# Cross attention with heads of 8: the weighted sums taken three chunks at a time instead of two, a third pair of buffers for the exponentials, and split queries kept in the tensor of the outputs

## The chip, the cores and the metric

The kernel runs on one core of one Trainium2 chip. The metric is the device time of one execution in microseconds; the time before is the median of 3 runs, and one execution was taken by the hardware profiler. All times below are of that core. Five engines work side by side, each in the order of its own program: PE (TensorE; PEld is its loading of weights), DVE (VectorE), ACT (ScalarE), POOL (GpSimd) and SP (which issues the transfers). They wait for one another through semaphores only.

## The reference, cut to what matters

Four decoder layers run one after the other on `x` (8 batches, 100 tokens, 128 columns) with a context of 8 x 1444 rows of 96 columns. Layers 0, 2 and 3 have a cross attention with 16 heads of 8 columns, and these three are what is changed. In the last layer, as in the two others but for masks, biases and the layer norm:

```python
q = (h @ q_w + q_b).reshape(B, T, H, HD).transpose(0, 2, 1, 3)
k = (enc @ k_w + k_b).reshape(B, S, H, HD).transpose(0, 2, 1, 3)
v = (enc @ v_w + v_b).reshape(B, S, H, HD).transpose(0, 2, 1, 3)
attn = jnp.einsum('bhtd,bhsd->bhts', q, k) * scale
attn = jnp.where(enc_mask[:, None, None, :], neg, attn)
attn = jax.nn.softmax(attn, axis=-1)
ca = jnp.einsum('bhts,bhsd->bhtd', attn, v).transpose(0, 2, 1, 3).reshape(B, T, C)
x = x + ca @ out_w + out_b
```

Here `B` = 8, `T` = 100 queries, `H` = 16 heads, `HD` = 8 and `S` = 1444 keys. Layer 1 has heads of 64 and other code, which stays as it is.

## The kernel before, in words

Each of the three cross attentions is a software pipeline over the batches (`pipeline`, L729): a loop of ten iterations, i = -1 to 8. An iteration works on three batches at once. In a full one (i = 1 to 6) it

- prepares batch i+1: keys (`pe_key`, L484, four pieces) and values (`pe_value`, L503, three pieces) are projected by PE, copied out of PSUM by ACT (L495, L516), the keys' low halves are made by DVE (L500), SP copies both halves into `Kcat`, and POOL spreads the split queries from `QR` over masked blocks, `Qbd` (L689), with the last 16 queries apart in `Qleft` (L684);
- finds the maxima of batch i: 39 *units* (`pe_unit8`, L458), each a product of 128 queries with 482 keys into one of three PSUM banks (L477; the last three units are four small products, L480), which DVE reduces (L670). From the maxima come row shifts: transposed on PE (L561, L562), split by DVE into `nmTh` and `nmTl` (L657, L659), and copied into two rows of `Qbd` by SP (L727);
- makes the output of batch i-1: 48 *score products* ST (L569), four for each of the 12 chunks of keys, numbered k = 4c + g. Each writes 400 columns into one of three PSUM banks; ACT takes the exponential (L635) into an SBUF buffer for P (`pt_of`, L601), and the *weighted sums* PV (`pe_pv8`, L605, L612) multiply P of one chunk by the values: 8 products of 200 columns, on four 32-column tiles of the array at once, which the trace counts as 16.

The order on PE is written out by hand in `pe_iter8` (L537), in 39 steps s. A step does a key or value piece where one is due, one unit, and one or two ST (the 48 are spread over steps 0 to 32). After ST number k with g = 1 at an even chunk c from 2 on (k = 9, 17, 25, 33, 41) it does the PV of the two chunks before, 32 counted products in a row; the last two chunks follow at step 34. I call such a run of PV a block: 6 in an iteration. Steps 30 to 38 hold the first 9 units of the next batch, the transposes (s = 33), the last PV block (s = 34), the sums of the rows of P (L589, s = 36) and, spread over partitions, their inverses (L596, s = 38). I call steps 0 to 32 the score stretch and the rest the tail. ACT copies the finished PV bank into `osb` (L640) once all 12 chunks are in; DVE inverts the sums (L663) and writes the batch's columns of `O8` (L674), which is another name for the tensor `YS`.

An ST waits until the exponential three numbers back has been taken (L568, bank free). ACT waits, before the first exponential of a chunk, until PV of the chunk that last held its buffer is done (L633); there are four buffers, two in `PT` and two in `PT2`. PV of a chunk waits for its four exponentials (L607).

The queries of all batches are made before the pipeline (`qr_pe`, `qr_act`, `qr_dve`): DVE rounds one of four groups of heads into `QR` (L425) and forms its low half in the same place (L428). POOL's part of an iteration (L677) waits for the last ST of the batch whose `Qbd` it overwrites. In layer 3 (n = 2) it also issues a transfer of the mask.

Of the kernel before, what the change touches and what calls it, by code (L numbers as in the profile page):

```python
# [29 lines left out]
N = B * S  # L30
# [43 lines left out]
def build(nc, xT_d, ctxT_d, ctxN_d, w0_d, w2_d, w3_d, wf_d, ff1_d, ff2_d, bias_d, const_d, tmask_d, cmask_d, out_d):  # L74
    with ExitStack() as ctx:
        def sb(name, shape, dt=F32, scope=ctx):
            return scope.enter_context(nc.sbuf_tensor(name, shape, dt))
# [3 lines left out]
        def sem(name):  # L81
            if name not in names:
                names[name] = ctx.enter_context(nc.semaphore(name))
            return names[name]
# [15 lines left out]
        def bcol(name, rows=128):  # L100
            return bias[0:rows, BI[name]:BI[name] + 1]
# [21 lines left out]
        VW = 8 * 17  # L123
        Vaug = [sb(f"Vaug{p}", [128, NT * VW + 16], F32, e8c) for p in range(3)]
        Qbd = [sb(f"Qbd{p}", [128, 4, GQ], F32R, e8c) for p in range(3)]
        QR = sb("QR", [128, 4, N], F32R, e8c)
        osb = sb("osb", [128, GQ], F32, e8c)
        Qleft = [sb(f"Qleft{p}", [128, 320], F32R, e8c) for p in range(3)]
        rec = sb("rec", [S, 4, 4], F32, e8c)
# [3 lines left out]
        nmTh8 = sb("nmTh8", [4, GQ], F32R, e8c)  # L133
        nmTl8 = sb("nmTl8", [4, GQ], F32R, e8c)
        PT2 = sb("PT2", [128, 2, HQ], F32, e8c)
        e8c.close()
        e8s = ExitStack()
        self8b = self_buffers("8", e8s)
# [266 lines left out]
                taken(ins, name) if a else ins.then_inc(sem("x_half"), 1)  # L405


        def qr_pe(pe, n, src, first, second):
            for g in range(4):
                dense(pe, f"qr{n}_{g}", [(wcol(n, "qr", g), src)], first=first, second=second)  # L410
                prep0(pe, n, 3 + g)
# [10 lines left out]
        def qr_dve(dve, n):  # L422
            for g in range(4):
                gone(dve, f"qr{n}_{g}")
                dve.tensor_copy(QR[:, g, :], qf[g % 2]).then_inc(sem("qr_high"), 1)  # L425
                dve.wait_ge(sem("qr_high"), 4 * n + g + 1)

                dve.scalar_tensor_tensor(QR[:, g, :], QR[:, g, :].bitcast(F32), bcol("negsel"), qf[g % 2],  # L428
                                         ALU.mult, ALU.add).then_inc(sem("qr_split"), 1)
                prep0(dve, n, 3 + g)  # L430

# [105 lines left out]
        def pe_iter8(pe, n, i, r, prep, mxs, out):  # L537
            gp, gm, go = 2 + B * n + i, 1 + B * n + i, B * n + i
            pp, pm, po = (r + 1) % 3, r, (r - 1) % 3
            peeled = isinstance(i, int)  # L540
            if out:
                wait(pe, "mrow_loaded8", go, 32)
            for s in range(UNITS):
                if prep and s in KP and not (peeled and i == -1):
                    k = KP.index(s)
                    if k == 0:
                        wait(pe, "v_copied", gp, 0)
                        wait(pe, "nm_split8", gm, 0)
                        if i >= 1:
                            wait(pe, "on8", go, 0)  # L550
                    pe_key(pe, n, gp, k, 3)
                if prep and s in VP and not (peeled and i == -1):
                    pe_value(pe, n, gp, VP.index(s), 3)
                if mxs and s == TURN:
                    wait(pe, "nm_ready8", gm, 2)
                    if prep:
                        wait(pe, "v_copied", gp, 4)
                    if out:
                        wait(pe, "on8", go, 0)
                    for j in range(3):  # L560
                        pe.transpose(PS[0:4, 3, 128 * j:128 * j + 128], nm8[:, j:12:3], ident)  # L561
                    pe.matmul(PS[0:4, 3, 384:GQ], nmleft[:, :], left16, start=True, stop=True).then_inc(sem("nmT8"), 1)  # L562
                for u, g, ru in units(s, gm, gp, pm, pp, prep, mxs):
                    pe_unit8(pe, n, u, g, ru, peeled and i == -1, peeled and i == 0)
                if out:
                    for k in st_of(s):
                        c, g = k // 4, k % 4
                        wait(pe, "exp8", go, k - 2)  # L568
                        pe.matmul(PS[0:TC[c], 4 + k % 3, 0:GQ], Kcat[po][:, g, TO[c]:TO[c] + TC[c]],  # L569
                                  Qbd[po][:, g, :], start=True, stop=True).then_inc(sem("st8"), 1)  # L570
                        if g == 1 and c >= 2 and c % 2 == 0:
                            pe_pv8(pe, go, po, c - 2)
                            pe_pv8(pe, go, po, c - 1)
                        if i == B and k % 8 == 7 and 16 <= k < 48:
                            if k == 23:
                                tile_free(pe, OUT8[n])
                                wait(pe, "max_read8", B * (n + 1), UNITS)
                            dense_part(pe, OUT8[n], out_terms(n), 0, k // 8 - 2, k // 8 - 1)
                    if s == ST_STEPS + 1:
                        pe_pv8(pe, go, po, NT - 2)  # L580
                        pe_pv8(pe, go, po, NT - 1)
                    if s == RECIP - 1:
                        wait(pe, "pv_copied8", go, 1)
                        if mxs:
                            wait(pe, "nm_split8", gm, 1)
                        else:
                            wait(pe, "on8", go, 0)
                        for e in range(4):
                            last = pe.matmul(PS[0:S, 3, GQ + 4 * e:GQ + 4 * e + 4], osb[:, S * e:S * (e + 1)], sumrow,  # L589
                                             start=True, stop=True)  # L590
                        last.then_inc(sem("sums8"), 1)
                    if s == RECIP + 1:
                        wait(pe, "rec8", go, 1)
                        for e in range(4):
                            for j in range(4):
                                last = pe.matmul(PS[32 * j:32 * j + 32, 3, S * e:S * (e + 1)],  # L596
                                                 rec[:, e, j:j + 1].broadcast_to([S, 32]), ident[0:S, 0:S],
                                                 start=True, stop=True, skip_group_check=True)
                        last.then_inc(sem("bcast8"), 1)

        def pt_of(c):  # L601

            return (PT2 if c // 2 % 2 else PT)[:, c % 2, :]

        def pe_pv8(pe, go, po, c):  # L605

# [11 lines left out]
        def act_iter8(act, n, i, r, prep, mxs, out):  # L618
            gp, go = 2 + B * n + i, B * n + i
            pp = (r + 1) % 3  # L620
            for s in range(UNITS):
                if prep and s - 1 in KP and not (isinstance(i, int) and i == -1):
                    act_key(act, gp, KP.index(s - 1), 3)
                if prep and s - 1 in VP and not (isinstance(i, int) and i == -1):
                    k = VP.index(s - 1)
                    if k == 0 and (not isinstance(i, int) or i >= 1):
                        wait(act, "pv8", gp - 3, NT)
                    act_value(act, gp, pp, k, 3)
                if out:
                    for k in st_of(s):  # L630
                        c, g = k // 4, k % 4
                        if g == 0:
                            wait(act, "pv8", go, c - c % 2 - 2)  # L633
                        wait(act, "st8", go, k + 1)
                        act.activation(pt_of(c)[0:TC[c], GQ * g:GQ * (g + 1)], PS[0:TC[c], 4 + k % 3, 0:GQ],  # L635
                                       ACT.Exp, scale=S8).then_inc(sem("exp8"), 1)
            if out:
                wait(act, "pv8", go, NT)
                wait(act, "on8", go, 0)
                act.activation(osb[:, :], PS[:, 7, 0:GQ], ACT.Copy).then_inc(sem("pv_copied8"), 1)  # L640
# [36 lines left out]
        def pool_iter8(pool, n, i, r, prep, mxs, out):  # L677
            gp = 2 + B * n + i
            pp = (r + 1) % 3
            if prep:  # L680
                if not isinstance(i, int) or i >= 1:
                    wait(pool, "st8", gp - 3, 4 * NT)
                    settle(pool)
                pool.tensor_tensor(Qleft[pp][:, :].rearrange("p (g e) -> p g e", e=80)[:, :, 0:16],  # L684
                                   QR[:, :, bass.ds((i + 1) * S + 84, 16)].bitcast(F32),
                                   mask4[:, 3:4].unsqueeze(2).broadcast_to([128, 4, 16]), ALU.mult)\
                    .then_inc(sem("qbd_built"), 1)
                for g in range(4):
                    pool.tensor_tensor(Qbd[pp][:, g, :].rearrange("p (j q) -> p j q", j=4),  # L689
                                       QR[:, g, cols(i + 1)].bitcast(F32).unsqueeze(1).broadcast_to([128, 4, S]),  # L690
                                       mask4.unsqueeze(2).broadcast_to([128, 4, S]), ALU.mult)\
                        .then_inc(sem("qbd_built"), 1)
                if n == 2:
# [949 lines left out]
```

## Time and profile before

| what | value |
|---|---|
| median of 3 runs | 2246.67 us (2244.6 to 2251.06) |
| profiled execution, own time | 2248.16 us |
| its span, first to last instruction | 2246.3 us |
| mean granted clock of TensorE | 0.97 of 2.4 GHz |
| busy share: PE, PEld, DVE, ACT, POOL | 94%, 67%, 58%, 53%, 17% |
| transfers | 89.92 MB, mean 40 GB/s |

The span is what the profile's rows add up to; the time of the execution holds 1.9 us more around it. An engine's busy share is an average over stages with different limits. Matmuls are pipelined and their ends are modelled, so PE's share alone does not tell how much of its time a shorter program would give back; the distance between starts does. The chain of waits is followed back from the last instruction: what lies on it set the end. In a row of the timeline the first two numbers are the start and the length in us of a run of like instructions, and what stands in brackets at the end is the idle time of the engine before it and what ended it.

### The profile page before, as it was taken

How to read it: one execution, taken by the hardware profiler on the slowest of the kernel's cores; microseconds unless marked ns; L12 is line 12 of the kernel's file. 1: busy time of each engine (PE TensorE's matmuls, PEld its weight loads, DVE VectorE, ACT ScalarE, POOL GpSimd, SP SyncE). 2: the span in 40 equal slices, each digit the busy share in tenths (PEclk: the TensorE clock that was granted, in tenths of full speed). 3: DMA queues.
4: the chain of work that ended last, by engine and by line, in shares of the span. 5: the costliest groups of instructions: out<-in, count | busy, mean ns of one | idle time of the engine just before them, and what ended most of it. 6: DMA issues, size and time to landing. Idle time of an engine off the chain costs nothing.

```text
span 2246.3 us, 38773 instructions
## 1 busy us (share of the span) xinstructions
PE 2114.3 (94%) x15128; PEld 1495.6 (67%) x15128; DVE 1309.0 (58%) x2373; ACT 1191.6 (53%) x3220; POOL 384.4 (17%) x300
## 2 busy tenths in 40 slices
PE   6999999899899999999999988999999988999998
PEld 4666665555677777777765666666656666666665
DVE  5676761252577777777752656766723556666651
ACT  1456565471566666666642624565650631655654
POOL 5000100031221212121101650101000652001000
PEclk9999999999999999999999988999999998999999
DMA  3424211101000000000001024233100004242210
GB/s 91 92 51 91 61 41 39 52 1 31 21 22 12 11 22 22 12 21 1 1 1 49 1 60 98 53 70 81 41 2 32 1 21 91 51 100 53 64 28 8
DMA packets 21076, 89.92 MB, mean 40 GB/s; under 512 B 5882, under 2 KB 6686, under 8 KB 20510
## 3 DMA queue, kind: packets, MB, share of 16 engines
q1 hardware_dynamic: 20638, 87.25, 15.9%
q8 instruction: 121, 1.98, 0.4%
q14 instruction: 61, 0.50, 0.1%
q0 software_dynamic: 256, 0.19, 0.0%
HBM read 33.33 MB, written 0.41 MB: 15 GB/s over the span
## 4 chain that ended last, share of the span: by engine, by line
PE 76%; DVE 10%; ACT 6%; DMA 3%; issue 2%; SPq 1%; POOL 1%; ACTq 0%; DVEq 0%; POOLq 0%
PE PS L569 10%; PE PS L304 9%; PE PS L1045 9%; PE PS L1063 9%; PE PS L612 9%; PE PS L1030 6%; PE PS L477 5%; DVE mx L670 4%; ACT PT L635 3%; PE PS L328 3%; PE PS L508 3%; PE PS L489 3%; PE PS L480 2%; PE PS L755 2%; PE PS L775 1%
## 5 line engine op out<-in xcount | busy, mean ns | idle before, releaser
L670 DVE TENSOR_REDUCE mx<-PS 128x1 f32<-128x482 f32 (+1 forms) x936 | 562.4, 648 | 266.5 <-PE PS L477 170.4
L635 ACT ACTIVATE PT<-PS 128x400 f32<-128x400 f32 (+1 forms) x1152 | 503.5, 517 | 332.4 <-PE PS L569 331.9
L569 PE MATMUL PS<-Qbd,Kcat 128*128 128x400 f32 (+1 forms) x1152 | 403.4, 390 | 20.3 <-ACT PT L635 17.0
L477 PE MATMUL PS<-Kcat,Qbd 128*128 128x482 f32 (+1 forms) x864 | 368.2, 443 | 18.3 <-DMA Kcat<-kl 9.1
L569 PEld LDWEIGHTS PS<-Qbd,Kcat 128*128 128x128 f32 (+1 forms) x1152 | 213.5, 187 | 159.0 <-ACT PT L635 111.5
L1118 DVE TENSOR_REDUCE mx<-PS 128x1 f32<-128x482 f32 (+3 forms) x312 | 205.3, 658 | 151.6 <-PE PS L1045 150.9
L1086 ACT ACTIVATE P<-PS,shift 128x482 f32<-128x482 f32 (+1 forms) x288 | 189.4, 658 | 75.6 <-DVE shift L1122 75.6
L612 PE MATMUL PS<-PT,Vaug 128*32 128x200 f32 (+1 forms) x4608 | 227.8, 338 | 0.0
L1093 ACT ACTIVATE Ph<-PS 128x512 fp32r<-128x512 f32 (+4 forms) x312 | 178.9, 576 | 86.2 <-PE PS L1030 85.9
L1127 DVE TENSOR_TENSOR Pl<-PS,Ph 128x512 fp32r<-128x512 f32 (+4 forms) x312 | 205.3, 660 | 10.2 <-ACT Ph L1093 9.4
L477 PEld LDWEIGHTS PS<-Kcat,Qbd 128*128 128x128 f32 x864 | 164.5, 195 | 64.5 <-issue 24.9
L1063 PE MATMUL PS<-Ph,nhl 128*96 128x512 f32 (+1 forms) x576 | 182.6, 398 | 2.8 <-DVE Pl L1127 2.3
L612 PEld LDWEIGHTS PS<-PT,Vaug 128*32 128x32 f32 (+1 forms) x4608 | 135.4, 110 | 71.0 <-ACT PT L635 25.5
L1030 PE MATMUL PS<-const,P 128*128 128x128 f32 (+1 forms) x1152 | 173.0, 272 | 0.0
L1030 PEld LDWEIGHTS PS<-const,P 128*128 128x128 f32 (+1 forms) x1152 | 139.8, 137 | 43.4
L328 PEld LDWEIGHTS PS<-const 128*128 128x128 f32 x852 | 121.6, 206 | 54.5 <-DVE mx L670 18.6
L328 PE MATMUL PS<-const 128*128 128x112 f32 x852 | 136.5, 298 | 17.2 <-DVE BIG L840 4.0
L1045 PE MATMUL PS<-ch,Qh 96*128 96x482 f32 (+3 forms) x312 | 144.2, 462 | 4.2 <-ACT P L1086 4.2
L852 ACT ACTIVATE Pe<-PS,smx 100x100 f32<-100x100 f32 x384 | 125.9, 390 | 23.4 <-DVE srec L834 22.8
L684 POOL TENSOR_TENSOR Qleft<-QR,const 128x64 fp32r<-128x64 f32 x24 | 7.0, 291 | 682.3 <-PE PS L569 647.1
L1045 PE MATMUL PS<-ch,Ql 96*128 96x482 f32 (+3 forms) x312 | 118.5, 380 | 0.0
L1045 PE MATMUL PS<-cl,Qh 96*128 96x482 f32 (+3 forms) x312 | 118.5, 380 | 0.0
(155 smaller groups left out, 2921.4 us busy)
## 6 DMA issues: line engine op xcount, KB each, us to landing
Kcat<-kh SPq DMA_DIRECT2D x192, 180.5 KB, 3.8
Kcat<-kl SPq DMA_DIRECT2D x96, 180.5 KB, 5.1
ctxT<-in_ctxT SPq DMA_DIRECT2D x24, 541.5 KB, 4.2
raw<-in_ctxN SPq DMA_DIRECT2D x8, 576.0 KB, 3.6
raw<-in_ctxT SPq DMA_DIRECT2D x8, 541.5 KB, 4.2
WF<-in_wf SPq DMA_DIRECT2D x1, 4096.0 KB, 12.3
W<-in_w SPq DMA_DIRECT2D x1, 2688.0 KB, 9.0
W<-in_w SPq DMA_DIRECT2D x1, 1664.0 KB, 7.9
```

The source lines that it names most:

```text
L304: ins = pe.matmul(dst, lhsT, part, start=(i == 0), stop=(i == len(terms) - 1))
L328: pe.matmul(PS[:, bank, 0:112], ident, const[:, 0:112], start=True, stop=True, skip_group_check=True)
L477: last = pe.matmul(out, Qbd[r][:, t // 3, q0:q0 + 128], Kcat[r][:, t // 3, part], start=True, stop=True)
L569: pe.matmul(PS[0:TC[c], 4 + k % 3, 0:GQ], Kcat[po][:, g, TO[c]:TO[c] + TC[c]], Qbd[po][:, g, :], start=True, stop=True).then_inc(sem("st8" ...
L612: last = pe.matmul(PS[32 * j:32 * j + 32, 7, 2 * S * s:2 * S * (s + 1)], Vaug[po][0:TC[c], VW * c + 17 * pr:VW * c + 17 * pr + 32], pt_of( ...
L635: act.activation(pt_of(c)[0:TC[c], GQ * g:GQ * (g + 1)], PS[0:TC[c], 4 + k % 3, 0:GQ], ACT.Exp, scale=S8).then_inc(sem("exp8"), 1)
L670: dve.tensor_reduce(mx8[0:rows, u // 3, u % 3:u % 3 + 1], PS[0:rows, u % 3, 0:MC[u % 3]], AX.X, ALU.max).then_inc(sem("max_read8"), 1)
L1030: last = pe.transpose(PS[0:TC[c], 4 + u % 2, at + 128 * j:at + 128 * j + r], p1_of(bb, 4 * g + j)[0:r, TO[c]:TO[c] + TC[c]], ident[0:r, 0:r])
L1045: last = pe.matmul(PS[0:rows1(i), bank1(b, s), 0:MC[s % 3]], ql[:, g % 2, q], cc[p][:, part1(s % 3)], start=(a == 0), stop=(a == 2))
L1063: last = pe.matmul(PS[0:C, 6 + g % 2, 0:width1(g)], n[bb % 2][0:TC[c], c, :], x_[0:TC[c], u % 2, at:at + width1(g)], start=(c == 0 and a = ...
L1118: dve.tensor_reduce(mx1[0:r, i, s % 3:s % 3 + 1], PS[0:r, bank1(b, s), 0:MC[s % 3]], AX.X, ALU.max)\
L1127: last = dve.tensor_tensor(Pl[0:rows, u % 2, lo:hi], PS[0:rows, 4 + u % 2, lo:hi], Ph[0:rows, u % 2, lo:hi].bitcast(F32), ALU.subtract)
```

## The change

PV is done in blocks of three chunks, after ST number k = 13, 25 and 37, and at step 34 for the last three: 4 blocks in an iteration. P has six buffers, the two of `PT3` added; ACT's wait before a chunk's first exponential names the chunk six back. The tensor `QR` is gone; its four groups lie in the four quarters of `YS`, turned by one, so that the fourth group lies in the first quarter, which is the source `y` of the queries in layer 3. Because of the turn POOL builds `Qleft` with two instructions where one was.

```diff
-        QR = sb("QR", [128, 4, N], F32R, e8c)
...
         PT2 = sb("PT2", [128, 2, HQ], F32, e8c)
+        PT3 = sb("PT3", [128, 2, HQ], F32, e8c)
...
+        def QR(g):
+
+            return YS[:, (g + 1) % 4, :]
+
...
-                dve.tensor_copy(QR[:, g, :], qf[g % 2]).then_inc(sem("qr_high"), 1)
+                dve.tensor_copy(QR(g).bitcast(F32R), qf[g % 2]).then_inc(sem("qr_high"), 1)
                 dve.wait_ge(sem("qr_high"), 4 * n + g + 1)
 
-                dve.scalar_tensor_tensor(QR[:, g, :], QR[:, g, :].bitcast(F32), bcol("negsel"), qf[g % 2],
+                dve.scalar_tensor_tensor(QR(g).bitcast(F32R), QR(g), bcol("negsel"), qf[g % 2],
                                          ALU.mult, ALU.add).then_inc(sem("qr_split"), 1)
...
-                        if g == 1 and c >= 2 and c % 2 == 0:
-                            pe_pv8(pe, go, po, c - 2)
-                            pe_pv8(pe, go, po, c - 1)
+                        if g == 1 and c >= 3 and c % 3 == 0:
+                            for c3 in range(c - 3, c):
+                                pe_pv8(pe, go, po, c3)
...
                     if s == ST_STEPS + 1:
-                        pe_pv8(pe, go, po, NT - 2)
-                        pe_pv8(pe, go, po, NT - 1)
+                        for c3 in range(NT - 3, NT):
+                            pe_pv8(pe, go, po, c3)
...
-            return (PT2 if c // 2 % 2 else PT)[:, c % 2, :]
+            return (PT, PT2, PT3)[c // 2 % 3][:, c % 2, :]
...
-                            wait(act, "pv8", go, c - c % 2 - 2)
+                            wait(act, "pv8", go, c - 5)
...
-                pool.tensor_tensor(Qleft[pp][:, :].rearrange("p (g e) -> p g e", e=80)[:, :, 0:16],
-                                   QR[:, :, bass.ds((i + 1) * S + 84, 16)].bitcast(F32),
-                                   mask4[:, 3:4].unsqueeze(2).broadcast_to([128, 4, 16]), ALU.mult)\
+                left = Qleft[pp][:, :].rearrange("p (g e) -> p g e", e=80)[:, :, 0:16]
+                at = bass.ds((i + 1) * S + 84, 16)
+                pool.tensor_tensor(left[:, 3:4, :], YS[:, 0:1, at], mask4[:, 3:4].unsqueeze(2).broadcast_to([128, 1, 16]), ALU.mult)
+                pool.tensor_tensor(left[:, 0:3, :], YS[:, 1:4, at], mask4[:, 3:4].unsqueeze(2).broadcast_to([128, 3, 16]), ALU.mult)\
                     .then_inc(sem("qbd_built"), 1)
                 for g in range(4):
                     pool.tensor_tensor(Qbd[pp][:, g, :].rearrange("p (j q) -> p j q", j=4),
-                                       QR[:, g, cols(i + 1)].bitcast(F32).unsqueeze(1).broadcast_to([128, 4, S]),
+                                       QR(g)[:, cols(i + 1)].unsqueeze(1).broadcast_to([128, 4, S]),
                                        mask4.unsqueeze(2).broadcast_to([128, 4, S]), ALU.mult)\
                         .then_inc(sem("qbd_built"), 1)
```

## Rows read from the trace of the kernel before

**Rows 1.** The page: busy times of the engines, and the chain by engine.

```profile
PE 2114.3 (94%) x15128; PEld 1495.6 (67%) x15128; DVE 1309.0 (58%) x2373; ACT 1191.6 (53%) x3220; POOL 384.4 (17%) x300
...
PE 76%; DVE 10%; ACT 6%; DMA 3%; issue 2%; SPq 1%; POOL 1%; ACTq 0%; DVEq 0%; POOLq 0%
```

**Rows 2.** The chain of waits: the same point of iterations, two per layer.

```profile
192.72 1.70 DVE mx L670 x3
...
313.46 1.70 DVE mx L670 x3
...
1491.33 1.70 DVE mx L670 x3
...
1612.07 1.70 DVE mx L670 x3
...
1987.25 2.49 DMA Qbd<-nmTl
...
2110.38 2.78 DMA Qbd<-nmTl
```

**Rows 3.** Busy time by stretch: an iteration, its score stretch, layer 0's last iteration.

```profile
core 0: us, PE busy (x) PEld busy (x) DVE busy (x) ACT busy (x) POOL busy (x), PEclk, DMA share, GB/s
192.72:232.96 40.24, 39.35 (x366) 27.12 (x366) 27.20 (x51) 24.01 (x58) 3.55 (x6) 1.00 0.32 71
195.50:230.40 34.90, 34.07 (x291) 23.76 (x287) 21.89 (x40) 23.08 (x56) 0.13 (x1) 1.00 0.36 81
...
346.21:378.89 32.68, 29.66 (x296) 17.11 (x288) 0.83 (x2) 21.24 (x50) 0.00 (x0) 0.95 0.01 2
```

**Rows 4.** Timeline of PE in one iteration: block, wait late in the stretch, tail.

```profile
205.81 0.53 PE L569 MATMUL PS<-Qbd,Kcat 128*128 128x400 f32 x2
206.27 1.56 PE L612 MATMUL PS<-PT,Vaug 128*32 128x200 f32 x32
207.76 0.48 PE L477 MATMUL PS<-Kcat,Qbd 128*128 128x482 f32 x1
208.08 0.34 PE L569 MATMUL PS<-Qbd,Kcat 128*128 128x400 f32 x1
208.26 0.38 PE L477 MATMUL PS<-Kcat,Qbd 128*128 128x482 f32 x1
208.48 0.53 PE L569 MATMUL PS<-Qbd,Kcat 128*128 128x400 f32 x2
...
221.93 0.85 PE L569 MATMUL PS<-Qbd,Kcat 128*128 128x400 f32 x2 [0.22 <-ACT PT L635]
...
231.22 1.57 PE L612 MATMUL PS<-PT,Vaug 82*32 82x200 f32 x32
232.72 0.70 PE L477 MATMUL PS<-Kcat,Qbd 128*128 128x480 f32 x2
```

**Rows 5.** The same timeline in narrow windows: last ST, second and last PV rounds.

```profile
205.99 0.35 PE L569 MATMUL PS<-Qbd,Kcat 128*128 128x400 f32 x1
...
206.47 0.52 PE L612 MATMUL PS<-PT,Vaug 128*32 128x200 f32 x8
...
207.48 0.35 PE L612 MATMUL PS<-PT,Vaug 128*32 128x200 f32 x4
```

**Rows 6.** Timeline of ACT in the same iteration.

```profile
208.46 1.70 ACT L635 ACTIVATE PT<-PS 128x400 f32<-128x400 f32 x4 [0.95 <-PE PS L569]
...
220.49 0.50 ACT L635 ACTIVATE PT<-PS 128x400 f32<-128x400 f32 x1 [2.33 <-PE PS L569]
```

**Rows 7.** The chain of waits in that iteration's tail.

```profile
232.96 1.70 DVE mx L670 x3
234.65 0.18 DVE rec L663
```

**Rows 8.** What PE waited for in an iteration of layer 3: total, times, longest.

```profile
PE PS L477 <- DMA Qbd<-nmTl: 0.7, 1, 0.7
```

**Rows 9.** Groups of instructions on POOL: Qbd and Qleft.

```profile
L689 POOL TENSOR_TENSOR Qbd<-QR,const 128x400 fp32r<-128x400 f32 x96 | 78.8, 850 | 0.0
L684 POOL TENSOR_TENSOR Qleft<-QR,const 128x64 fp32r<-128x64 f32 x24 | 7.0, 291 | 682.3 <-PE PS L569 647.1 <-DVE QR L428 35.2
```

## The prediction, made before the changed kernel ran

> **What bounds the kernel now.** I read the page first, then the chain of waits, then the busy times of single stretches and last the timelines of PE and ACT in one iteration. The page says that PE is busy 94% of the span and that 76% of the chain that ended last is PE's own work [rows 1]. That is an average, so I look at the three cross attentions alone. The chain passes the same point of successive iterations at 192.72 and 313.46 us in layer 0, three iterations apart, which is 40.25 us each; at 1491.33 and 1612.07 in layer 2, again 40.25; at 1987.25 and 2110.38 in layer 3, 41.04 [rows 2]. There are 6 full iterations in each layer, and two more (i = 7 and 8) that make outputs with less beside them.
>
> Within one full iteration PE is busy 39.35 of 40.24 us, ACT 24.01 and DVE 27.20 [rows 3]. So PE sets the pace as long as it has something to do, and what a shorter PE program gives back is read from distances between starts. The score stretch takes 34.90 us, and ACT is busy 23.08 of it. In the tail it is DVE that ends last: the chain there runs along three reductions in 1.70 us, and then the reciprocal [rows 7]. In layer 3 PE also waits 0.7 us in each iteration for the rows that SP copies into `Qbd` [rows 8], which is nearly all of the 0.8 us by which its iterations are longer.
>
> **The change, part by part.**
>
> *Two blocks fewer.* Take the block of 206.27 us. The last ST before it starts at 205.99 [rows 5]; ST and unit follow one another after 0.18 us where nothing interferes (208.08 to 208.26), unit and ST after 0.22 (208.26 to 208.48) [rows 4]. So PE would have been free for the next product at 206.17. The unit behind the block starts at 207.76 and takes 0.32 instead of 0.22 until its successor starts [rows 4], so the block has taken 207.76 - 206.17 + 0.10 = 1.69 us of PE. The block is 8 rounds of four tiles; between the second round (206.47) and the last (207.48) lie six of them, 0.168 us each [rows 5]. Eight rounds are 1.35 us. The remaining 0.34 us is the price of going into the 32-column tiles and out again. It is paid per block and not per chunk, so a third chunk costs 4 x 0.168 = 0.67 us and no more. Six blocks become four: -0.68 us per iteration, and over 24 output iterations 48 x 0.34 = -16.3 us at most.
>
> By the Trainium skill's pages "TensorEngine Tiling (Array Packing)", Key Properties, and "TensorE: Matmul & The Clock Gate", Part 2, a change of tiling mode drains the array, and a drain is some 128 cycles. An estimate from these pages, at 2.4 GHz and twice per block, is 0.11 us, and the 48 blocks would then be worth 5.1 us and not 16.3. The row disagrees: it shows 0.34, and I go by the row.
>
> *One chunk moves into the tail.* Before, 10 chunks are done in the score stretch and 2 behind it; after, 9 and 3. The stretch loses another 0.67 us. In the tail DVE covers a part. At 232.96 it has one reduction ready, 0.57 us (a third of 1.70) [rows 7], so it is busy to 233.53; the unit that it needs next starts at the end of the block, 232.72 [rows 4], which becomes 233.39, and with 0.48 us for a product after a block [rows 4] is there at 233.87. DVE loses 0.35 us and all behind it comes that much later. Cover gone, it would be the whole 0.67; nothing is the other bound. In layer 3 this 0.35 lies under the 0.7 us for which PE waits for the transfer anyway [rows 8], whose source is made from work ahead of the block, so I take nothing there.
>
> *ACT's waits.* PE waits for exponentials at a few places of an iteration. One late in the stretch costs 0.22 idle and a pair of ST of 0.85 instead of 0.53 us, together 0.5 [rows 4]: ACT had stood idle 2.33 us behind the block at k = 33 and then has a copy of values to make as well [rows 6]. No block stands at k = 33 after the change, so this 0.5 goes. Against it each of the three longer blocks in the stretch lets ACT run dry for longer, since only three banks of scores are ready ahead of it. ACT idles 0.95 us behind a block of two [rows 6], so some 1.6 behind one of three. I take 0.1 us per block for what PE feels of it, near nothing, because ACT has 11.8 us to spare in the stretch [rows 3]; the bounds are nothing and the full 0.67. Net: -0.2 us per iteration, between -0.5 and +1.5.
>
> *ACT's wait for a buffer* (L633) names an older chunk. PE does PV in order and ahead of the ST that ACT waits for next, so that wait never ends last, before or after; queued behind it are only the exponentials that need this ST. Zero, covered by the ST wait itself.
>
> *Queries in `YS`.* DVE's two instructions per group keep shape and type, no semaphore is added, and an output's columns are written only two iterations after its queries were read. Zero. POOL gains an instruction: from 850 ns for 400 columns and 291 for 64 [rows 9] a column costs 1.66 ns and an instruction 0.185 us before its first column, so 0.19 us per batch. Where it stands at the start of a layer, ahead of the first unit, I count it in full, 3 x 0.19 = +0.6 us. In the loop it is hidden: POOL works 3.55 of 40.24 us [rows 3] on blocks that are needed some 30 steps later.
>
> *Iterations 7 and 8* have no units in the tail, so nothing covers the moved chunk, and its 0.67 cancels what the stretch loses. Two switches remain, -0.68; but in layer 0's last iteration PE is idle 32.68 - 29.66 = 3.0 us [rows 3], waiting in turn with ACT. I take half, -0.34.
>
> **The sum.** Layers 0 and 2: 12 x (-0.68 - 0.67 - 0.2 + 0.35) = -14.4. Layer 3: 6 x (-0.68 - 0.67 - 0.2) = -9.3. Last iterations: 6 x -0.34 = -2.0. POOL: +0.6. Together -25.1 us. The profiled execution took 2248.16 us by its own time, of which its span is 2246.3; I expect 2223 against it. The median of the runs is 1.5 us lower, 2246.67, so I predict 2221.5.
>
> **The rivals.**
>
> *ACT hands its idle time on (slower).* Mechanism: behind a three-chunk block ACT starts dry, and each of the three blocks in the stretch makes PE wait the full 0.67 us at the next ST. Then 2.0 us come back per iteration: 12 x 0.8 + 6 x 0.45 + 6 x 1.67 + 0.6, about +23 us, 2269. For it: the 0.5 us wait above is of this kind, and ACT's copies stand among the exponentials. Against it: behind a block it is ACT that waits for PE, 0.95 and 2.33 us, and not PE for ACT [rows 6]. The gain is gone when about 0.35 us per block is handed on (25 us over 72 blocks), and it is slower by more than 0.3% from 0.44.
>
> *The same at half strength (no change).* About 0.35 us per block: 2246.
>
> *The switch is cheaper than it looks (smaller gain).* Only the gap from 206.17 to the block's first product at 206.27 [rows 4], 0.10 us, would belong to the switch; the rest would be work that a longer block pays elsewhere, such as its first and last round running in less company. Then 48 x 0.24 = 11.5 us are lost from the gain: 2233. By the Trainium skill's drain ("TensorE: Matmul & The Clock Gate", Part 2), an estimated 0.11 us per block, the time would come out close by.
>
> **How the numbers follow.** The forecast has a chance of 0.75; the cheaper switch 0.10; ACT at half strength 0.07; ACT in full 0.08. With ACT's waits at -0.5 or at +0.2 and the tail covered wholly or not at all, the forecast's own range is 2211 to 2231. To hold 8 in 10 the range takes in the cheaper switch and part of the half-strength case: 2211 to 2244. A measurement of this kernel tells 0.3%, 6.7 us, from no change. Faster by more than that are the first two cases and a little of the third, 0.85; within it 0.06; slower 0.09.
>
> **What would show it.** Right: PE's weighted sums stand in runs of 48 counted products, 2.2 us from the first start to the next other product; layers 0 and 2 have iterations of about 39.05 us and layer 3 of 39.5; PE's wait for `Qbd` in layer 3 falls by half; DVE waits some 0.35 us in the tail of layers 0 and 2; POOL has two short rows for `Qleft`. Wrong: iterations of 40 us or more; new waits of PE for ACT at the first ST's behind a block; a block of three that takes 2.5 us or more; the reciprocal of the tail more than 0.5 us later behind DVE's last split than before.

## The result, and the profile after

The changed kernel takes 2230.4 us (median of 5 runs, 2224.05 to 2231.07) against 2246.67 (5 runs, 2242.36 to 2251.06): a ratio of 0.9924, with a 95% interval of 0.9906 to 0.9942. That is 16.3 us faster; 25.1 were forecast, and the range of 2211 to 2244 holds the result. The profiled executions, 2230.4 us with a span of 2228.5 and 2248.16 with 2246.3, differ by 17.8 us.

The page of the changed kernel, busy times and chain by engine, which answer to [rows 1]:

```profile
PE 2100.0 (94%) x15128; PEld 1505.2 (68%) x15128; DVE 1310.9 (59%) x2373; ACT 1188.9 (53%) x3220; POOL 388.2 (17%) x324
...
PE 80%; DVE 6%; ACT 5%; DMA 3%; issue 2%; POOL 1%; SPq 1%; ACTq 0%; POOLq 0%; DVEq 0%
```

PE is busy for 14.3 us less. The chain has moved from DVE (10% to 6%) to PE (76% to 80%), which the tail will explain. (Lines of code after stand four lower than before: ST is L573, a unit L481, PV L616.) The chain of waits gives the iterations, as in [rows 2]; the first two rows are the same product of layer 0, three iterations apart, the last two the transfer of layer 3, two apart:

```profile
191.12 0.82 PE PS L600 x32
...
308.86 0.82 PE PS L600 x32
...
2012.50 3.04 DMA Qbd<-nmTl
...
2092.08 3.06 DMA Qbd<-nmTl
```

Layer 0 went from 40.25 to 39.25 us an iteration (117.74 / 3), and layer 2, whose points stand at 1482.80 and 1600.51, to 39.24; layer 3 went from 41.04 to 39.79 (79.58 / 2). The transfer on layer 3's chain, 2.49 and 2.78 us in [rows 2], is now 3.04 to 3.06. The same copy in layer 0, in the kernel before:

```profile
71.04 1.81 DMA Qbd<-nmTl
```

It was longer in layer 3 already before the change; experiment 5 shows by what.

PE's timeline of one iteration of layer 0, the changed kernel (start, length, what, idle time before it):

```profile
198.79 2.24 PE L616 MATMUL PS<-PT,Vaug 128*32 128x200 f32 x48
200.96 0.49 PE L481 MATMUL PS<-Kcat,Qbd 128*128 128x482 f32 x1
201.29 0.34 PE L573 MATMUL PS<-Qbd,Kcat 128*128 128x400 f32 x1
201.47 0.38 PE L481 MATMUL PS<-Kcat,Qbd 128*128 128x482 f32 x1
...
213.56 0.45 PE L573 MATMUL PS<-Qbd,Kcat 128*128 128x400 f32 x1 [0.43 <-ACT PT L639]
...
226.06 2.25 PE L616 MATMUL PS<-PT,Vaug 128*32 128x200 f32 x48
228.24 0.70 PE L481 MATMUL PS<-Kcat,Qbd 128*128 128x480 f32 x2
228.93 0.87 PE L593 MATMUL PS<-const,osb 128*100 128x4 f32 x8
229.66 0.69 PE L481 MATMUL PS<-Kcat,Qbd 128*128 128x482 f32 x2
230.27 0.89 PE L600 MATMUL PS<-const,rec 100*32 100x100 f32 x32
```

And the last three of these rows in the kernel before, which [rows 4] did not hold:

```profile
233.41 0.87 PE L589 MATMUL PS<-const,osb 128*100 128x4 f32 x8
234.14 0.69 PE L477 MATMUL PS<-Kcat,Qbd 128*128 128x482 f32 x2
234.87 0.89 PE L596 MATMUL PS<-const,rec 100*32 100x100 f32 x32
```

The blocks are runs of 48, 2.17 us from first start to the next other product (198.79 to 200.96). From the start of the tail's block to the product with the inverses the tail took 234.87 - 231.22 = 3.65 us before [rows 4] and takes 230.27 - 226.06 = 4.21 now, 0.56 more. The rest of the iteration took 40.25 - 3.65 = 36.60 and takes 39.24 - 4.21 = 35.03, 1.57 less.

The sum of the profiled executions, by distances between the ends of successive outputs (L678): ten iterations of layers 0 and 2 give 10.2 us, five of layer 3 7.4, the three first iterations (from the first finished split `nmTl` on) 3.7 and the three of i = 7 1.0, together 22.4. One of the five of layer 3 took 42.18 us before, the other four 40.84 to 41.22, so about 1 us of the 7.4 is that one's. The iterations i = 8 cost 0.9 more, the starts of the layers 0.5 (layer 3's 1.6 more, the other two 1.1 less), the end of the program 3.1. What is left, 17.8, is the difference of the two executions (before rounding, 22.39 less 4.55).

### The profile page after: what moved, and what is told of

Its sections match the earlier page's. It is cut to its first block, busy times and chain, and to the rows that moved or that the text cites. A ratio compares the mean times of both kernels' runs of the same rounds, so it can differ in the third digit from the quotient of the medians.

```text
span 2228.5 us, 38797 instructions
## 1 busy us (share of the span) xinstructions
PE 2100.0 (94%) x15128; PEld 1505.2 (68%) x15128; DVE 1310.9 (59%) x2373; ACT 1188.9 (53%) x3220; POOL 388.2 (17%) x324
## 4 chain that ended last, share of the span: by engine, by line
PE 80%; DVE 6%; ACT 5%; DMA 3%; issue 2%; POOL 1%; SPq 1%; ACTq 0%; POOLq 0%; DVEq 0%
PE PS L573 10%; PE PS L304 10%; PE PS L1050 9%; PE PS L1068 9%; PE PS L616 9%; PE PS L481 7%; PE PS L1035 6%; PE PS L328 3%; PE PS L493 3%; PE PS L484 2%; ACT PT L639 2%; PE PS L512 2%; PE PS L760 2%; DVE mx L674 2%; PE PS L780 1%
## 5 line engine op out<-in xcount | busy, mean ns | idle before, releaser
L573 PE MATMUL PS<-Qbd,Kcat 128*128 128x400 f32 (+1 forms) x1152 | 393.9, 385 | 16.2 <-ACT PT L639 13.1
L481 PE MATMUL PS<-Kcat,Qbd 128*128 128x482 f32 (+1 forms) x864 | 372.5, 448 | 23.3 <-DMA Kcat<-kl 9.1
L573 PEld LDWEIGHTS PS<-Qbd,Kcat 128*128 128x128 f32 (+1 forms) x1152 | 213.2, 186 | 137.1 <-ACT PT L639 96.7
L616 PE MATMUL PS<-PT,Vaug 128*32 128x200 f32 (+1 forms) x4608 | 217.7, 337 | 0.0
L481 PEld LDWEIGHTS PS<-Kcat,Qbd 128*128 128x128 f32 x864 | 164.5, 195 | 78.3 <-issue 32.3
L1132 DVE TENSOR_TENSOR Pl<-PS,Ph 128x512 fp32r<-128x512 f32 (+4 forms) x312 | 205.3, 660 | 10.2 <-ACT Ph L1098 9.5
L616 PEld LDWEIGHTS PS<-PT,Vaug 128*32 128x32 f32 (+1 forms) x4608 | 140.5, 110 | 62.1 <-issue 12.3
L857 ACT ACTIVATE Pe<-PS,smx 100x100 f32<-100x100 f32 x384 | 126.0, 384 | 23.4 <-DVE srec L839 22.4
L690 POOL TENSOR_TENSOR Qleft<-YS,const 128x16 fp32r<-128x16 f32 x24 | 5.1, 214 | 659.5 <-PE PS L573 626.0
```

Of the source, the lines that this page charges most:

```text
L481: last = pe.matmul(out, Qbd[r][:, t // 3, q0:q0 + 128], Kcat[r][:, t // 3, part], start=True, stop=True)
L616: last = pe.matmul(PS[32 * j:32 * j + 32, 7, 2 * S * s:2 * S * (s + 1)], Vaug[po][0:TC[c], VW * c + 17 * pr:VW * c + 17 * pr + 32], pt_of( ...
L1132: last = dve.tensor_tensor(Pl[0:rows, u % 2, lo:hi], PS[0:rows, 4 + u % 2, lo:hi], Ph[0:rows, u % 2, lo:hi].bitcast(F32), ALU.subtract)
```

## The experiments

The theory is the prediction's: two switches into the 32-column tiles less, a chunk moved into the tail, some of ACT's waits gone. The rivals: the blocks' price is something else, and ACT hands idle time on. Experiments 1 to 4 had one set of runs of the kernel before (median of 13: 2248.67), 5 to 7 another (7 runs: 2245.9).

**1. Only the blocks undone.** Six buffers, queries in `YS`, but blocks of two.

```diff
-                        if g == 1 and c >= 3 and c % 3 == 0:
-                            for c3 in range(c - 3, c):
+                        if g == 1 and c >= 2 and c % 2 == 0:
+                            for c3 in range(c - 2, c):
...
-                        for c3 in range(NT - 3, NT):
+                        for c3 in range(NT - 2, NT):
```

> The changed kernel with the weighted sums back in blocks of two; six buffers, queries in YS and POOL's two instructions for Qleft stay. Switch theory (the whole gain is from two blocks fewer, each worth 0.34 us of PE, and one chunk out of the score stretch): iterations of layers 0 and 2 go back from 39.24 to 40.25 us and the time to about 2247 us, as before the change or up to 2 us above it for the starts of the layers. Rival (part of the gain comes from the two more buffers or from the queries' place): iterations stay at 39.5 us or below, 2235 us or less.

2248.1 us (10 runs), ratio 0.9999, interval 0.998 to 1.0018. The chain of waits at two points of layer 0, and what PE waited for in one iteration of layer 3:

```profile
190.90 0.89 PE PS L600 x32
...
311.75 0.89 PE PS L600 x32
```

```profile
PE PS L481 <- DMA Qbd<-nmTl: 1.1, 1, 1.1
```

An iteration is 120.85 / 3 = 40.28 us, the old value: the gain is the blocks' alone. Without them the rest of the change costs something in layer 3, where PE waits 1.1 us for the transfer and not 0.7 [rows 8] and iterations are mostly 41.4 us long. So that part is not free there; experiment 5 asks why.

**2. Blocks of one** (the same edit with 1: twelve blocks).

> The changed kernel with every chunk a block of its own, 12 per iteration. Switch theory: against the kernel before six blocks more at 0.34 us, 2.04 us, and one chunk goes from the tail into the score stretch, which costs 0.1 net: iterations of 42.4 us in layers 0 and 2. Rival (ACT's idle time behind a block is what PE pays for, 0.67 us per chunk of block length): shorter blocks let ACT run dry less, and iterations stay at 40.7 us or fall below 40.25.

2265.72 us, one run. Busy times of an iteration of layer 0, and a block of one in PE's timeline:

```profile
195.36:236.51 41.15, 40.20 (x365) 26.72 (x366) 27.46 (x50) 24.67 (x57) 3.69 (x6) 1.00 0.31 69
```

```profile
230.06 0.89 PE L616 MATMUL PS<-PT,Vaug 82*32 82x200 f32 x16
230.88 0.49 PE L481 MATMUL PS<-Kcat,Qbd 128*128 128x482 f32 x1
```

41.15 lies between the two expectations. To see why, I added up the distances between PE's starts in layer 0, as a mean of four iterations. Undisturbed, the next start follows 0.18 us after an ST and 0.217 after a unit, and a chunk of PV takes 0.672. What a block takes beyond its chunks (on the way in, on the way out and at its successor) I call the blocks' part; what other starts behind ST's and units are late, the scores' part. The blocks' part goes from 2.34 us before to 4.95 here (0.44 of it a wait for an exponential), the scores' part from 4.34 to 2.11, and the rest of the iteration, pieces and tail, gets 0.52 longer; together that is the 0.9. More switches cost what they should, about 0.4 us each; with shorter blocks the ST's and units are less late, which fits an ACT that keeps up. Both effects are there, with opposite signs.

**3. Blocks of four** (the same edit with 4: three blocks).

> The changed kernel with three blocks of four chunks, the last in the tail. Switch theory alone: one block fewer, 0.34 us, and one more chunk out of the stretch into the tail, where DVE is idle already and covers nothing: 39.24 - 0.34 = 38.9 us per iteration of layers 0 and 2. Rival (ACT runs dry behind a long block and PE then waits for it): each of the two blocks in the stretch lasts 0.67 us longer with no more scores in hand, and iterations take 39.7 us or more, with new waits of PE for ACT at the score products behind a block.

2236.49 us, one run. An iteration of layer 0 by busy times, and PE's and ACT's timelines in it:

```profile
192.76:232.69 39.93, 39.00 (x370) 27.42 (x373) 27.11 (x50) 23.67 (x57) 3.69 (x6) 1.00 0.32 71
```

```profile
213.84 0.45 PE L573 MATMUL PS<-Qbd,Kcat 128*128 128x400 f32 x1 [0.43 <-ACT PT L639]
...
220.11 0.85 PE L573 MATMUL PS<-Qbd,Kcat 128*128 128x400 f32 x2 [0.21 <-ACT PT L639]
...
227.75 2.92 PE L616 MATMUL PS<-PT,Vaug 128*32 128x200 f32 x64
230.60 0.69 PE L481 MATMUL PS<-Kcat,Qbd 128*128 128x480 f32 x2
```

```profile
218.67 0.50 ACT L639 ACTIVATE PT<-PS 128x400 f32<-128x400 f32 x1 [3.69 <-PE PS L573]
```

Here the rival holds: 39.93 and not less than 39.24. ACT runs dry for up to 3.69 us behind a block, and the scores' part is 5.28 us, 1.0 more than with blocks of three (4.31). Of this the waits that the profile names are 0.6 us in all against 0.4; the rest shows only as longer distances between starts. The blocks' part fell by 0.40, the pieces took 0.1 more, and the iteration is 0.69 longer. Three chunks beat one, two and four.

**4. The tail back to two chunks** (blocks of 3, 3, 3, 1 and 2: one more switch).

```diff
+                        if k == 45:
+                            pe_pv8(pe, go, po, 9)
...
-                        for c3 in range(NT - 3, NT):
+                        for c3 in range(NT - 2, NT):
```

> The changed kernel with chunk 9 taken out of the tail's block and done as a block of one behind score product 45: blocks of 3, 3, 3, 1 and 2. Tail theory (a chunk in the tail's block costs 0.56 us there): from the start of the tail's block to the first product that spreads the inverses 3.65 us again instead of 4.21, and in the score stretch 0.67 for the chunk and 0.34 for one more block: 39.24 - 0.56 + 1.01 = 39.7 us per iteration of layers 0 and 2. Rival (the tail is set by the transfer of the shifts or by ACT's copy, not by the block's length): the tail stays at 4.2 us and iterations take 40.2 us.

2231.35 us (4 runs), ratio 0.9922, interval 0.9895 to 0.9949. The chain of waits, two points of layer 0 and two of layer 3, three iterations apart each:

```profile
185.40 0.33 PE PS L565 x3
...
303.62 0.33 PE PS L565 x3
...
2012.24 0.33 PE PS L565 x3
...
2130.40 0.33 PE PS L565 x3
```

39.41 us (118.22 / 3) in layer 0, 0.17 more than after, and 39.39 (118.16 / 3) in layer 3, 0.40 less. It came out better than both expectations. From the start of the tail's block to the product with the inverses it takes 3.53 us and not the 3.65 expected, so the chunk's whole 0.68 left the tail: PE's 0.12 us of idle time there, which the kernel before had, did not come back. In the stretch the chunk costs its 0.67, the fifth block 0.25, and the scores' part is 0.09 smaller. The sum for all of them, layer 0, in us:

| | before | after | blocks of one | blocks of four | this one |
|---|---|---|---|---|---|
| blocks in an iteration | 6 | 4 | 12 | 3 | 5 |
| blocks' part | 2.34 | 1.59 | 4.95 | 1.19 | 1.84 |
| scores' part | 4.34 | 4.31 | 2.11 | 5.28 | 4.22 |
| pieces and tail | 6.87 | 6.66 | 7.39 | 6.77 | 6.66 |
| iteration | 40.25 | 39.24 | 41.13 | 39.92 | 39.40 |

In layer 3 PE no longer waits for the transfer; the next experiment shows why.

**5. POOL issues the mask's transfer first.** In layer 3 POOL makes `Qleft`, then `Qbd`, then issues the mask's transfer. Experiment 1 left the split of `Qleft` as the suspect. POOL's timeline in layer 3, the kernel before and then after:

```profile
1983.81 0.28 POOL L684 TENSOR_TENSOR Qleft<-QR,const 128x64 fp32r<-128x64 f32 x1 [38.14 <-PE PS L569]
...
1987.29 0.55 POOL L697 DMA_DIRECT2D Kcat<-in_cmask  x1
```

```profile
2009.05 0.21 POOL L690 TENSOR_TENSOR Qleft<-YS,const 128x16 fp32r<-128x16 f32 x1 [35.62 <-PE PS L573]
2009.23 0.26 POOL L691 TENSOR_TENSOR Qleft<-YS,const 128x48 fp32r<-128x48 f32 x1
...
2012.69 0.55 POOL L702 DMA_DIRECT2D Kcat<-in_cmask  x1
```

The mask is issued 3.64 us after POOL's first instruction, 3.48 before. In the trace's records of transfers for this iteration its packets ran from 2.20 to 2.67 us after the split `nmTl` had ended (2.06 to 2.51 before), and the last packet of SP's copy of the row shifts ended at 2.67 instead of 2.28: the copy's end stands with the mask's. What PE waits for, the copy's landing, came 3.82 us after the split and not 3.47. The edit takes the mask out of that place:

```diff
+                if n == 2:
...
+                    pool.dma_start(Kcat[pp][98:99, :, :], cmask_d[bass.ds(i + 1, 1), :, :].bitcast(U8))\
+                        .then_inc(sem("mask_loaded"), 16)
                 left = Qleft[pp][:, :].rearrange("p (g e) -> p g e", e=80)[:, :, 0:16]
...
-                if n == 2:
...
-                    pool.dma_start(Kcat[pp][98:99, :, :], cmask_d[bass.ds(i + 1, 1), :, :].bitcast(U8))\
-                        .then_inc(sem("mask_loaded"), 16)
```

> The changed kernel with POOL's transfer of the mask in layer 3 issued ahead of Qleft and Qbd and not behind them. Collision theory (POOL's second instruction for Qleft moves the mask's packets from 2.06 to 2.20 us behind DVE's last split, and they hold up the end of the rows that SP copies into Qbd, from 2.28 to 2.67): the mask is through before the rows start, PE no longer waits for them in layer 3, and its iterations take 39.24 us as in the other layers instead of 39.80; the layer's first unit, which waits for the mask, starts some 2 us earlier. Together 5 us less than the changed kernel, about 2225 us. Rival (the rows land late in layer 3 because of POOL's writes or of the other queue's state, not because of the mask's packets): iterations of layer 3 stay at 39.8 us.

2225.17 us (4 runs), ratio 0.9907, interval 0.9888 to 0.9926. What PE waited for in an iteration of layer 3, first the changed kernel, then this one:

```profile
PE PS L481 <- DMA Qbd<-nmTl: 0.5, 1, 0.5
...
```

```profile
PE PS L573 <- ACT PT L639: 0.4, 1, 0.4
```

The wait is gone; layer 3's iterations are 39.18 to 39.29 us, those of the other layers. The shift rows' packets now end at 2.28 as before, and they land at 2.57. That is earlier than in the kernel before, and the other traces fit: where the mask's packets start 2.06 us after the split (the kernel before), the rows land at 3.26 to 3.54; at 2.20 (the changed kernel) at 3.81 to 3.83; at 2.43 (experiments 2 and 4), or with no mask near, at about 2.57. Two iterations are an exception, one each of experiments 3 and 6: the mask's packets start at 2.21 to 2.22 there and the rows land at 2.60 and 2.62; the one of experiment 6 takes 39.22 us where its neighbours take 39.72 to 39.86. So by these landings the mask held up the rows in layer 3 before the change too, and the 0.7 us of [rows 8] were its price. That speaks against the rival as well: in experiments 2 and 4 POOL still writes `Qleft` and `Qbd` first, and the rows are in time.

The start of layer 3 changed as well. In the changed kernel POOL stands still ahead of the first mask transfer; the kernel before, then after:

```profile
1862.41 0.67 POOL L697 DMA_DIRECT2D Kcat<-in_cmask  x1
```

```profile
1852.36 0.67 POOL L702 DMA_DIRECT2D Kcat<-in_cmask  x1 [2.82 <-issue]
```

The profile shows nothing that POOL waited for in these 2.82 us, and why they came with the change stays open. From DVE's last split of the queries the layer's first unit, which needs the mask, starts after 7.10 us in the kernel before, 9.36 in the changed one and 7.03 here; the first finished split `nmTl` comes after 42.55, 44.96 and 44.24 us. The interval overlaps the changed kernel's, so the whole time alone does not tell the two apart; the iterations do.

**6. Products with constants in iteration 7's tail.** The last iterations differ between the traces with the granted clock. Busy times of the changed kernel, layers 0, 2 and 3's last iteration (i = 8), then the first two's beginning and a piece of the program's end; the columns are those of [rows 3], and the number behind POOL's is the granted clock:

```profile
340.10:372.96 32.86, 30.55 (x288) 18.28 (x288) 0.83 (x2) 20.75 (x50) 0.00 (x0) 0.90 0.01 1
1631.70:1665.90 34.20, 32.15 (x288) 19.18 (x288) 0.83 (x2) 20.80 (x50) 0.00 (x0) 0.85 0.01 2
2164.90:2196.30 31.40, 29.12 (x288) 16.84 (x288) 0.83 (x2) 20.26 (x50) 0.00 (x0) 1.00 0.01 2
...
343.00:350.00 7.00, 6.71 (x36) 4.20 (x39) 0.00 (x0) 5.90 (x14) 0.00 (x0) 0.51 0.00 1
1633.40:1643.60 10.20, 10.20 (x80) 6.35 (x74) 0.57 (x1) 6.15 (x14) 0.00 (x0) 0.50 0.01 2
...
2199.00:2204.00 5.00, 4.82 (x12) 2.74 (x12) 0.80 (x3) 0.00 (x0) 0.00 (x0) 0.66 0.00 0
```

Layer 0's last iteration begins with some 7 us at 0.51, which is the level of 1.2 GHz; layer 2's has 10 us of it; layer 3's has none and takes 31.40. Ahead of such a fall stands the tail of i = 7, which has no units. PE's timeline there, layer 0:

```profile
340.17 0.87 PE L593 MATMUL PS<-const,osb 128*100 128x4 f32 x8 [0.62 <-ACT osb L644]
341.38 0.89 PE L600 MATMUL PS<-const,rec 100*32 100x100 f32 x32 [0.35 <-DVE rec L667]
```

PE is idle for 0.62 and for 0.35 us. The edit puts constant products, whose result nobody reads, into that tail, three behind the block and two behind the sums (the trace counts two for each):

```diff
+                        if i == B - 1:
+                            warm(pe, 0, 3)
...
+                    if s == RECIP and i == B - 1:
+                        warm(pe, 0, 2)
```

> The changed kernel with five products of constants put into PE's idle time in iteration 7's tail, three behind the last block and two ahead of the spreading of the inverses. Clock theory (the last iteration of a layer takes 32.9 and 34.2 us where PE's clock falls to 1.2 GHz at its start and 31.4 where it doesn't, and it falls because of the 0.6 and 0.35 us in which PE has nothing to do just before): all three last iterations take 31.4 to 31.9 us with no half-clock stretch at their start, 3 to 4 us less in all. Rival (the fall is set by the last iteration's own thin stretch of score products, or falls anyway): half-clock stretches of 3.4 to 10.2 us stay there, and the time stays at 2230 us.

2227.16 us (4 runs), ratio 0.9914, interval 0.9893 to 0.9935. The same places in its trace:

```profile
343.00:350.00 7.00, 7.00 (x62) 3.90 (x62) 0.00 (x0) 5.10 (x14) 0.00 (x0) 1.00 0.00 1
1634.00:1644.00 10.00, 9.77 (x70) 5.24 (x70) 0.00 (x0) 8.10 (x22) 0.00 (x0) 1.00 0.00 0
2165.00:2172.00 7.00, 6.77 (x62) 3.66 (x61) 0.00 (x0) 5.10 (x14) 0.00 (x0) 1.00 0.00 0
```

The clock stays at 1.00, and the last iterations take 31.39, 31.39 and 31.64 us. In the seven traces without these products a stretch at the level of 1.2 GHz begins within 2.5 us of the tail's end in 20 of 21 last iterations, in this one and the next in none of 6. So it is the clock that set their differences; what the blocks are worth there at the full clock no run shows, since the kernel before had such a stretch in all three layers.

**7. All of it:** experiments 5 and 6, with the blocks one ST earlier.

```diff
-                        if g == 1 and c >= 3 and c % 3 == 0:
+                        if g == 0 and c >= 3 and c % 3 == 0:
```

> The changed kernel with the mask first, the five products in iteration 7's tail, and each block in the score stretch one score product earlier (behind k = 12, 24, 36). If both theories above hold: iterations of 39.2 us in all three layers, last iterations of about 31.4 us, and about 2221 us in all. The blocks' place by itself: PE waits for the exponentials of the last chunk of a block for a moment longer but meets ACT's copies of keys and values elsewhere; between -0.1 and +0.3 us per iteration, so 39.1 to 39.5 us in layers 0 and 2. Rival: a block that starts one product earlier waits for ACT each time, 0.4 us three times, 40.4 us.

2217.81 us (4 runs, 2215.63 to 2219.31), ratio 0.9869, interval 0.9849 to 0.989. That interval lies wholly below the changed kernel's, so this version beats both. Iterations are 39.05 to 39.24 in all three layers and the last ones 31.40 each. The blocks' earlier place is worth about 0.1 us an iteration (39.11 in layer 0, 39.23 in experiment 5); the rival's 40.4 falls.

## Why the prediction was right, and where its sizes were off

**Two blocks fewer: right, with its price.** From a block's first start to the next other product it takes 0.82 us with one chunk (experiment 2), 1.50 with two [rows 4], 2.18 with three and 2.85 with four (experiment 3): 0.68 per chunk, and 0.14 that no chunk explains. With 0.10 ahead of the block and 0.10 at its successor that is the 0.34 forecast. Over all blocks of an iteration (the table of experiment 4) it is 0.39 to 0.41 a block for blocks of two, three, four and one, so the two blocks gave 0.75 us where 0.68 was forecast. The rival of the cheaper switch, 0.10, falls. So does the estimate of 0.11 by the Trainium skill ("TensorE: Matmul & The Clock Gate", Part 2): a drain on the way in and one on the way out is about a third of what the four block sizes show.

**ACT's waits: right in sum, by two small misses.** In one iteration PE waited 0.6 us for ACT in two places; it is 0.4 in one now:

```profile
PE PS L569 <- ACT PT L635: 0.6, 2, 0.4
```

```profile
PE PS L573 <- ACT PT L639: 0.4, 1, 0.4
```

(The first is the kernel before, the second the kernel after, both layer 0.) Behind a block ACT is dry for 1.56 to 1.70 us, as forecast, and PE goes on without a wait (200.96 to 201.47 above); ACT's timeline after, behind that block:

```profile
201.67 0.90 ACT L639 ACTIVATE PT<-PS 128x400 f32<-128x400 f32 x2 [1.70 <-PE PS L573]
```

Switches, moved chunk and ACT's waits together were to shorten the stretch by 1.55 us; it is 1.57. That it fits so well is in part luck: the scores' part hardly moved (4.34 to 4.31) and 0.10 went at the pieces, so ACT gave 0.03 to 0.13 and not 0.2, and the switches 0.07 more than forecast. The rival in which ACT hands its idle time on is a real mechanism, but it decides at four chunks and not at three.

**The moved chunk in the tail: the term that was mis-sized.** I had put +0.35, because DVE was the last on the chain and had 0.32 us of work to cover a later unit. What I did not ask is how long PE itself stood idle there. In the two timelines, the steps from the block's successor on are 0.69, 0.73 and 0.73 us before, 0.69, 0.73 and 0.61 after: PE's idle time under DVE's chain was 0.12 us. The chunk's 0.68 minus 0.12 is the 0.56 measured. In experiment 3, where no idle time is left, the fourth chunk makes the tail 0.67 longer (4.88 us), which is its whole price. Now PE leads the tail and DVE waits for it; DVE's timeline after:

```profile
228.76 1.22 DVE L674 TENSOR_REDUCE mx<-PS 128x1 f32<-128x480 f32 x2 [0.40 <-PE PS L481]
```

DVE's wait of 0.35 was forecast and is 0.40; only it was not what set the end. The 0.20 us by which the cover was less than assumed make -1.01 of -1.20 per iteration in layers 0 and 2.

**Layer 3: the mechanism was right, one cover was not there.** The prediction let the moved chunk hide under the wait for the transfer, halving it, and POOL's new instruction in 36 us of idle time. The wait fell from 0.7 to 0.5 only. The step that failed is "in the loop it is hidden": POOL's results are needed late, but behind them on POOL's queue stands the mask's transfer, and 0.16 us later it meets SP's copy for longer: the rows land 3.82 us after the split instead of 3.26 to 3.54. The prediction took the wait of 0.7 us as given and did not ask what made it. It was the same transfer of the mask, so what was counted on as cover grew with the change. Experiment 1 shows the cost without the blocks (1.1 instead of 0.7), experiment 5 that moving the mask removes the whole wait. So layer 3 gained 1.25 and not 1.55 an iteration.

**Iterations 7 and 8: partly right.** The first three gained 0.44, 0.19 and 0.40 us, where 0.34 was forecast. Those of i = 8 changed by +1.08, +1.39 and -1.58; experiment 6 shows that the clock decides these. The end of the program is 3.1 us longer, and stretches at the lower clock stand there after (0.66 from 2199 to 2204, 0.72 from 2209 to 2215) and none before. From the last output on it takes 26.3 us before, 29.4 after with 6.8 us at the lower level, and 30.1 to 31.1 in the experiments with 8 to 10 us of it; that the clock is the cause there is read from these times and not tested. No term of the sum had a place for the clock. The mean clock is 0.97 in both executions; its falls come at other places.

**The account.** The forecast of -25.1 misses the profiled -17.8 by 7.3 us: 2.3 in the full iterations (tail and layer 3), 1.9 in the last ones and 3.1 at the end. By the iterations' usual lengths, 0.19 in twelve and 0.30 in six, the first would be 4.1; it is less because the kernel before had one long iteration in layer 3 (1.1 us) and because layer 2's first iteration gained 1.8. POOL's +0.6 at the starts looks right in sum (0.5) and is not: layer 3's start alone cost 1.6 more, with POOL's 2.82 us in it, and the others' 1.1 less cannot be told apart from the clock's falls there.

## What to carry to other kernels

Where two engines finish a stretch together, cover is the idle time of the engine that gets the new work, counted on its own timeline, and not the slack of the one that the chain names. A grouping that saves switches starves the neighbour in turn: measure one size to each side, as here two and four chunks around three. When an instruction is added to an idle engine, look at what stands behind it on that queue, transfers above all. And before a wait is counted on as cover, find what makes it: the change may move that too.

## What the runs showed of the hardware that was not expected

- SP's copy of 6.2 KB landed about 2.57 us after its source was ready when the mask's transfer was not near. With that transfer of POOL's, 22.6 KB on another queue, starting its packets at 2.06 us the copy landed at 3.26 to 3.54, at 2.20 us at 3.81 to 3.83, and at 2.43 us at about 2.57 again.
- Doubling the number of switches (experiment 2) cost 0.9 us an iteration and not 2, because the ST's and units were late by 2.11 us in all and not by 4.34.
- A tail with two idle gaps of 0.62 and 0.35 us was followed by 7 to 10 us at the level of 1.2 GHz in two of three layers (over all traces in 20 of 21 cases); five products with constants in these gaps kept the clock at 2.4 GHz there in all three, and again in experiment 7.
